# Layer 0 of a two-layer decoder: logits, low-rank and base weights in one product of 648 columns

## The edit

For batches 1 to 6 the 136 and the 512 weight columns lie side by side as 648 columns. Each of the three passes over y multiplies them in two halves of 324: the first half holds logits, low-rank and 188 base columns and goes to one of two PSUM banks in turn, the second half 324 base columns. The low-rank product of the batch before comes after the first pass, and for batches 1 to 6 it is written in two pieces, of 188 and 324 columns. The signal that logits are ready is given after the last pass. Batches 0 and 7 keep separate products; in batch 7 the logits come behind the first base pass and the low-rank product. On VectorE `finish` of the batch before moves ahead of the gates, and for batches 1 to 6 it is two additions.

```diff
--- before.py
+++ after.py
@@ -129,11 +129,15 @@
 
         return [w[:, WCOLS + at:WCOLS + at + KT * n].rearrange("p (k n) -> p k n", k=KT) for w in (wg_hi, wg_lo)]
 
-    base_hi, base_lo = borrowed(0, D)
-    yT_hi, yT_lo = borrowed(KT * D, 128)
+    WIDE = NLG + D
+    HALF = WIDE // 2
+    CUT = HALF - NLG
+    wide_hi, wide_lo = borrowed(0, WIDE)
+    base_hi, base_lo = wide_hi[:, :, NLG:WIDE], wide_lo[:, :, NLG:WIDE]
+    lg_hi, lg_lo = wide_hi[:, :, 0:NLG], wide_lo[:, :, 0:NLG]
+    yT_hi, yT_lo = borrowed(KT * WIDE, 128)
     base_raw = keep["base_raw"]
     lg_raw = own["junk"][:, :, :].rearrange("p h n -> p (h n)")[:, 0:KT * NLG].rearrange("p (k n) -> p k n", k=KT)
-    lg_hi, lg_lo = borrowed(KT * D + KT * 128, NLG)
     lb_hi, lb_lo = [w.rearrange("p k n -> p (k n)") for w in borrowed(KT * D + KT * 128 + KT * NLG, D // KT)]
     lowT_hi, lowT_lo = [w.rearrange("p k n -> p (k n)") for w in borrowed(KT * D + KT * 128 + KT * NLG + D, 128 // KT)]
 
@@ -160,7 +164,9 @@
     p_y = b_kv
     p_yT = bank[0][:, 0:512].rearrange("p (k n) -> p k n", k=KT)
     p_r = [bank[1][:, 0:512], b_y]
-    p_lg = b_o[:, 0:256]
+    joined = range(1, B - 1)
+    p_front = [b_q if n % 2 else b_o for n in range(B)]
+    p_lg = [p_front[n][:, 0:NLG] for n in range(B - 1)] + [bank[0][:, 840:840 + NLG]]
     p_t = bank[0][:, 512:640]
     p_t_last = b_o[:, 256:384]
     wb = bank[0][:, 768:768 + E0]
@@ -374,7 +380,9 @@
         def gates(n, before=None, between=None, after=None):
 
 
-            logits = p_lg[:, E0 * R0:NLG]
+            logits = p_lg[n][:, E0 * R0:NLG]
+            if before is not None:
+                finish(n - 1, before)
             wait_alone(dve, s_tick_dve, (s_lg, n + 1))
             V.max(v8[:, :], logits).then_inc(s_gate, 1)
             dve.wait_ge(s_gate, 8 * n + 1)
@@ -384,8 +392,6 @@
             V.tensor_copy(i8f[:, 0:3], i8[:, 0:3]).then_inc(s_gate, 1)
             if between is not None:
                 between()
-            if before is not None:
-                finish(n - 1, before)
             if after is not None:
                 after()
             dve.wait_ge(s_exp, n + 1)
@@ -402,7 +408,7 @@
             dve.wait_ge(s_gate, 8 * n + 8)
 
             V.scalar_tensor_tensor(out=low.rearrange("p (e r) -> p e r", e=E0),
-                                   in0=p_lg[:, 0:E0 * R0].rearrange("p (e r) -> p e r", e=E0), scalar=pr[:, 0:1],
+                                   in0=p_lg[n][:, 0:E0 * R0].rearrange("p (e r) -> p e r", e=E0), scalar=pr[:, 0:1],
                                    in1=wf[:, :].unsqueeze(2).to_broadcast([128, E0, R0]),
                                    op0=ALU.mult, op1=ALU.mult).then_inc(s_low, 1)
 
@@ -411,6 +417,10 @@
             dve.wait_ge(s_xb, n + 1)
             if not isinstance(n, int) or n > 0:
                 dve.wait_ge(s_st, 16 * n)
+            if n in joined:
+                V.tensor_tensor(x1[:, 0:CUT], p_front[n][:, NLG:HALF], xb[:, slot, 0:CUT], ALU.add)
+                V.tensor_tensor(x1[:, CUT:D], p_r[slot][:, 0:HALF], xb[:, slot, CUT:D], ALU.add).then_inc(s_x1, 1)
+                return
             V.tensor_tensor(x1, p_r[slot][:, :], xb[:, slot], ALU.add).then_inc(s_x1, 1)
 
         def y_parts(n):
@@ -566,6 +576,12 @@
 
         def low_out(n, slot):
             pe.wait_ge(s_ltlo, n + 1)
+            if n in joined:
+                for m, (a, w) in enumerate(((lowT_hi, lb_hi), (lowT_hi, lb_lo), (lowT_lo, lb_hi))):
+                    PE.matmul(p_front[n][:, NLG:HALF], a, w[:, 0:CUT], start=False, stop=(m == 2), skip_group_check=True)
+                    mm = PE.matmul(p_r[slot][:, 0:HALF], a, w[:, CUT:D], start=False, stop=(m == 2))
+                mm.then_inc(s_r, 1)
+                return
             product(p_r[slot][:, :], [((lowT_hi, lowT_lo), (lb_hi, lb_lo))], start=False).then_inc(s_r, 1)
 
         def x1_turn(n):
@@ -588,19 +604,37 @@
                 project_kv()
             if n > 0:
                 low_turn(n - 1)
-            if n == 0:
-                pe.wait_ge(s_wlo, 1)
             pe.wait_ge(s_ylo, n + 1)
-            product(p_lg[:, 0:NLG], [((yT_hi[:, k, :], yT_lo[:, k, :]), (lg_hi[:, k, :], lg_lo[:, k, :]))
-                                     for k in range(KT)]).then_inc(s_lg, 1)
-            if n == 0:
-                pe.wait_ge(s_whi, 3)
+            if n in joined:
+                for m, (a, w) in enumerate(((yT_hi, wide_hi), (yT_hi, wide_lo), (yT_lo, wide_hi))):
+                    if m == 1:
+                        if n == 1:
+                            pe.wait_ge(s_wlo, 4)
+                        low_out(n - 1, 1 - slot)
+                    for k in range(KT):
+                        PE.matmul(p_front[n][:, 0:HALF], a[:, k], w[:, k, 0:HALF], start=(m == 0 and k == 0),
+                                  stop=(m == 2 and k == KT - 1))
+                        mm = PE.matmul(p_r[slot][:, 0:HALF], a[:, k], w[:, k, HALF:WIDE], start=(m == 0 and k == 0), stop=False)
+                mm.then_inc(s_lg, 1)
+                mm = None
             else:
-                if n == 1:
-                    pe.wait_ge(s_wlo, 4)
-                low_out(n - 1, 1 - slot)
-            product(p_r[slot][:, :], [((yT_hi[:, k, :], yT_lo[:, k, :]), (base_hi[:, k, :], base_lo[:, k, :]))
-                                      for k in range(KT)], stop=False, second=(s_wlo, 3) if n == 0 else None).then_inc(s_base_mm, 1)
+                pairs = [((yT_hi[:, k, :], yT_lo[:, k, :]), (base_hi[:, k, :], base_lo[:, k, :])) for k in range(KT)]
+                if n == 0:
+                    pe.wait_ge(s_wlo, 1)
+                else:
+                    for k in range(KT):
+                        PE.matmul(p_r[slot][:, :], yT_hi[:, k, :], base_hi[:, k, :], start=(k == 0), stop=False)
+                    low_out(n - 1, 1 - slot)
+                product(p_lg[n], [((yT_hi[:, k, :], yT_lo[:, k, :]), (lg_hi[:, k, :], lg_lo[:, k, :]))
+                                  for k in range(KT)]).then_inc(s_lg, 1)
+                if n == 0:
+                    pe.wait_ge(s_whi, 3)
+                    product(p_r[slot][:, :], pairs, stop=False, second=(s_wlo, 3))
+                else:
+                    for a, w in ((yT_hi, base_lo), (yT_lo, base_hi)):
+                        for k in range(KT):
+                            mm = PE.matmul(p_r[slot][:, :], a[:, k, :], w[:, k, :], start=False, stop=False)
+                    mm.then_inc(s_base_mm, 1)
             if n > 0:
                 x1_turn(n - 1)
             if n == B - 2:
@@ -619,7 +653,7 @@
         return (lambda: low_turn(B - 1)), (lambda: low_out(B - 1, 1)), (lambda: x1_turn(B - 1)), (lambda: pe.wait_ge(s_xtlo, B))
 
     def base_read(pool):
-        pool.wait_ge(s_base_mm, B)
+        pool.wait_ge(s_base_mm, 1)
 
     def batches_done(pool):
         pool.wait_ge(s_x1, B)
```

## The program it belongs to

```python
def _L0_ffn_ref(x, gate_w, base_w, base_b, lora_A, lora_B):
    gate_logits = jnp.einsum('bsd,ed->bse', x, gate_w)
    weights, selected = jax.lax.top_k(gate_logits, 2)
    weights = jax.nn.softmax(weights, axis=2)
    result = jnp.einsum('bsd,od->bso', x, base_w) + base_b
    w_full = jnp.sum(jax.nn.one_hot(selected, 8) * weights[..., None], axis=2)
    low = jnp.einsum('bsd,erd->ebsr', x, lora_A)
    lora_out = jnp.einsum('ebsr,eor,bse->bso', low, lora_B, w_full)
    return result + 2.0 * lora_out

y = jnp.einsum('bsi,boi->bso', x, L0_cond_weight[itok_B_3_7])
x = x + _L0_ffn_ref(y, ...)
x = x + _L1_ffn_ref(_L1_cond_ref(x, ...), ...)
```

## Baseline

| | |
|---|---|
| median of 3 runs | 1238.61 us (1237.19 to 1240.08) |
| profiled execution, its own time | 1239.64 us |
| its span | 1237.4 us |
| PE busy | 1225.3 us, 99% |
| DVE busy | 859.6 us, 69% |
| ACT busy | 720.3 us, 58% |
| POOL busy | 675.3 us, 55% |
| chain that ended last | PE 96%, DVE 1%, ACT 1%, DMA 1% |

### Profiler output for the unedited kernel

The page is one execution under the profiler, slowest core; times in us unless marked ns, Lnnn a source line. Parts: engine busy times, 40 slices in busy tenths (PEclk is TensorE's granted clock), DMA queues, the critical chain, the costliest instruction groups (busy, mean ns, idle before and its releaser), DMA issues.

```text
span 1237.4 us, 32486 instructions
## 1 busy us (share of the span) xinstructions
PE 1225.3 (99%) x7162; PEld 1056.0 (85%) x7162; DVE 859.6 (69%) x2203; ACT 720.3 (58%) x1953; POOL 675.3 (55%) x741
## 2 busy tenths in 40 slices
PE   8999999999999999999999999999999999999998
PEld 4778888888888888888888888888888888888887
DVE  4656677676677676677676677676676776776665
ACT  3336656666655666655666655666665666555622
POOL 0546566655566655566655566655566655566300
PEclk9999999999999999999999999999999999999999
DMA  8965434344334344333334333334333434334301
GB/s 276 340 189 151 114 89 113 106 112 109 109 92 114 106 111 111 109 92 111 108 110 113 99 101 108 111 106 117 99 101 107 113 106 117 90 109 106 90 23 46
DMA packets 216778, 143.31 MB, mean 116 GB/s; under 512 B 163875, under 2 KB 177324, under 8 KB 216756
## 3 DMA queue, kind: packets, MB, share of 16 engines
q1 hardware_dynamic: 191476, 77.31, 24.7%
q10 hardware_dynamic: 20160, 48.96, 11.2%
q0 software_dynamic: 5120, 16.78, 4.9%
HBM read 134.43 MB, written 8.53 MB: 116 GB/s over the span
## 4 chain that ended last, share of the span: by engine, by line
PE 96%; DVE 1%; ACT 1%; DMA 1%; SPq 0%; POOL 0%; issue 0%; ACTq 0%; POOLq 0%
PE b_o L1178 18%; PE bank L1150 18%; PE b_y L1165 14%; PE b_q L1123 14%; PE bank L1171 12%; PE b_kv L1112 7%; PE b_q L1133 2%; PE b_kv L560 2%; PE b_o L768 1%; PE bank L549 1%; PE bank L740 1%; PE b_y L549 1%; DMA junk<-in_lgT 1%; PE b_o L549 1%; PE b_kv L1130 1%
## 5 line engine op out<-in xcount | busy, mean ns | idle before, releaser
L1304 ACT ACTIVATE P<-P,nb,rstd 128x640 f32<-128x640 f32 x252 | 231.7, 920 | 324.6 <-DVE nb L1432 318.1
L1426 DVE CUSTOM_DVE_ANT_0 P<-bank,mask 128x640 f32<-128x640 f32 x256 | 211.0, 824 | 121.8 <-PE bank L1150 114.4
L1280 ACT ACTIVATE pT_hi<-bank 128x512 fp32r<-128x512 f32 x320 | 179.5, 613 | 58.9 <-PE bank L1171 58.9
L1408 DVE TENSOR_TENSOR pT_lo<-bank,pT_hi 128x512 fp32r<-128x512 f32 x320 | 201.6, 675 | 1.4 <-ACT pT_hi L1280 1.4
L1534 POOL TENSOR_TENSOR oT_lo<-oT,oT_hi 128x512 fp32r<-128x512 f32 x64 | 82.5, 1289 | 196.2 <-ACT oT_hi L1284 196.1
L1171 PEld LDWEIGHTS bank<-ident,P 128*128 128x128 f32 x1280 | 146.4, 140 | 36.3 <-ACT P L1304 18.3
L1171 PE MATMUL bank<-ident,P 128*128 128x128 f32 x1280 | 174.4, 275 | 0.7 <-ACT P L1349 0.7
L1178 PE MATMUL b_o<-pT_hi,v_hi 128*128 128x512 f32 x320 | 138.3, 432 | 1.3 <-DVE pT_lo L1408 1.3
L1123 PE MATMUL b_q<-wg_hi,xT 128*128 (+1 forms) x512 | 138.2, 391 | 0.0
L1178 PE MATMUL b_o<-pT_lo,v_hi 128*128 128x512 f32 x320 | 126.3, 395 | 0.0
L1178 PE MATMUL b_o<-pT_hi,v_lo 128*128 128x512 f32 x320 | 125.6, 393 | 0.0
(11 more groups left out here) (243 smaller groups left out, 2661.2 us busy)
## 6 DMA issues: line engine op xcount, KB each, us to landing
xT<-x1T_dram ACTq DMA_DIRECT2D x62, 512.0 KB, 4.2
wg_raw<-in_wg SPq DMA_DIRECT2D x71, 320.0 KB, 4.1
raw<-in_kT SPq DMA_DIRECT2D x1024, 16.0 KB
bc<-rden_dram SPq DMA_DIRECT2D x64, 256.0 KB, 3.1
mask<-mask_dram ACTq DMA_DIRECT2D x62, 160.0 KB, 4.4
adapter<-in_loraT SPq DMA_DIRECT2D x5, 1024.0 KB, 7.1
x1T_dram<-base_raw ACTq DMA_DIRECT2D x8, 512.0 KB, 4.6
adapter<-in_xT SPq DMA_DIRECT2D x8, 256.0 KB, 9.2
```

The lines of the kernel that those rows point to most:

```text
L1280: A.activation(pT_hi[:, k % NPT], bank[(k % 4) // 2][:, 512 * (k % 2):512 * (k % 2) + 512], ACT.Copy).then_inc(s_pth, 1)
L1304: A.activation(P[:, h], P[:, h], ACT.Exp, bias=nb[:, h:h + 1], scale=rstd[:, par, h:h + 1], accum_out=den[:, h:h + 1]).then_inc(s_ex, 1)
L1408: V.tensor_tensor(pT_lo[:, k % NPT], bank[(k % 4) // 2][:, 512 * (k % 2):512 * (k % 2) + 512], pT_hi[:, k % NPT].bitcast(F32), ALU.subtrac ...
L1426: V.tensor_tensor_reduce(out=halves(P[:, h]), in0=bank[h % 2][:, :].rearrange("p (t n) -> p t n", t=2)[:, :, 0:NKEY // 2], in1=halves(mask ...
```

## Measured

New time over old: 1.0071, so slower.

The changed kernel took 1247.49 us (median; 1246.31 to 1247.55) against 1239.09 us (1237.19 to 1240.08) for the kernel before beside it: 8.4 us slower, ratio 1.0071, 95% interval 1.0059 to 1.0082. The profiled execution took 1247.48 us, with a span of 1245.2 us.

The account below looks back on a forecast made before the run. TensorE was taken to set the pace in layer 0, with VectorE preparing in its shadow. The terms -2.6 + 5.0 + 1.2 gave about +3.6 to +4 us, so 1242.4 us, range 1238.0 to 1246.0.

Parts of the forecast that it names:

- the size of these waits: Layer 0, batches 2 to 5: new TensorE stalls for y's low part, 1.3 us in batch 3, 4.5 to 6 us in all.
- The saving of the joined product: Layer 0, six batches: products of 4.9 us per batch become an estimated 4.4 us, saving about 2.6 us in all.
- The mechanism: Layer 0: maximum starts some 0.3 us behind the x1 transposes, VectorE's work slides 3.5 us, TensorE stalls for y's low part.
- The turn into layer 1: Batch 7: logits wait behind seven more 512-column products, 1.6 us, delaying the rotation ahead of layer 1 by 1.2 us.
- The way to the other side: x1 addition out of the gate chain, tables clear of GpSimd: stalls vanish, saving stays, 1236.5 us; chance of faster 0.07.

## Review

### Why the prediction had the direction right and the size wrong

The main cause of the 8.4 us (1247.49 against 1239.09): the joined product signals the logits behind its last pass, so VectorE's gates, rope tables and the two low-part subtractions behind them end after TensorE has run out of work. TensorE waited four times, 8.0 us in all, and ran at half clock behind one of these waits. With the half that holds the logits multiplied first, and all else as in the change, the kernel took 1239.21 us against 1238.27 for the kernel before. The step of the prediction that failed is the size of these waits, forecast at 4.5 to 6 us, and a cost that it left out, the half clock behind a wait: 1242.4 us were forecast.

- **The saving of the joined product**, put at 2.6 us, was right: steps took 8.76 instead of 9.22 us wherever nothing waited, 2.6 us over six batches. (The prediction's own rounded terms, 4.9 us a batch before and 4.4 after, would give 3.0.) With the rope tables made ahead of the logits, batch 7 in its old order and the page numbers of the keys read earlier, the changed kernel kept 1.0 us of it in the time (ratio 0.9989, interval 0.9980 to 0.9998); there one wait of 1.0 us was left, behind a store.
- **The mechanism**, that the maximum would begin 0.3 us behind the x1 transposes and TensorE would wait for y's low part in four batches, was right: 0.33 us, and four waits.
- **The size of these waits** is the term that was mis-sized: 4.5 to 6 us were forecast, 8.0 measured (1.7, 2.5, 2.5, 1.4). The prediction slid the old chain by 3.5 us as one rigid piece: the tables' end 4.5 us past the x1 transposes, a wait of 1.3 us in batch 3. But GpSimd's work slid as well. Its low part of a chunk of layer 1's weights starts when ScalarE has copied the chunk, and that stands behind the gates; so it met the first table in full, and its bias addition met the second. The tables took 1.89 and 1.75 us there instead of 1.35 and 0.68, ended 5.5 us past the transposes, and the wait was 2.5 us. (A slip of 0.1 us lies in it, too: TensorE asked for y's low part 0.03 us behind the start of its transpose at 56.14, not 0.11.) With GpSimd's chunks held back behind the tables, both took 0.68 us and the four waits shrank from 8.0 to 1.7 us, though the logits were as late as in the change; so the size came from the late signal and the overlap together. The Trainium skill, SBUF — State Buffer, section "SBUF: two separate sides", calls the port pair that VectorE and GpSimd share an exclusive lock, held for a whole instruction, which VectorE needs for two inputs from SBUF as the tables have; the trace agrees: a table instruction that began at 52.30 ended 0.55 us after GpSimd's, which ran from 52.10 to 53.64, and its 1.89 us are nearly three times the 0.67 to 0.68 us that such a table took alone.
- **The clock** was no term at all. Behind the second wait the granted clock fell to 0.50, the lower of its two levels (1.2 instead of 2.4 GHz), and products of 324 columns stood 0.27 instead of 0.15 us apart: 1.5 us. It fell again behind the gap ahead of layer 1: 1.4 us. Both are of the profiled execution, at a mean clock of 0.997; the 0.999 of the changed kernel's other three executions leaves room, by estimate, for one such stretch each. The Trainium skill, TensorE: Matmul & The Clock Gate, section "HAM oscillation — how this bites in real kernels", describes how idle time between bursts of products lets the next burst start at the lower rate; the trace bears this out in part: the products behind the wait began at the full clock and fell to the lower level about 1.0 us later, and of two waits of the same 2.49 us one was followed by it and one was not.
- **The turn into layer 1**, put at 1.2 us, took 1.4. With batch 7 in its old order alone (logits first, then the base products) the kernel took 1245.35 us instead of 1247.49, and the gap between the x1 transposes and layer 1's first transposes was 0.5 us instead of 2.0. Its profiled execution had no half clock behind that gap; that the order decides this is not shown, since its mean clock of 0.999 is that of most executions of the changed kernel.
- **The way to the other side**, 1236.5 us if the waits vanished, missed a second path. With the tables made ahead of the logits the four waits were all but gone, but the kernel took 1240.93 us: the late gates also delay the weight chunks, these the loads queued behind them, and so layer 1's cached keys, for which ScalarE waited 4.1 us ahead of batch 7's y in the profiled execution, the slowest of ten. With batch 7 as before as well it took 1241.19; with the page numbers of the keys read earlier on top, 1237.26.

In the one profiled execution the terms sum to 7.8 us, near the 8.4 of the medians, by luck: its first loads landed 2.1 us earlier than in the trace of the kernel before, a start that varies between executions and belongs to no kernel, and it had a second stretch of half clock (1.4 us) that the other executions seem not to have had.

### What to carry to other kernels

When products are joined, ask which result in them someone is waiting for, and finish that part first: here the order of the same 24 products was worth 8 us, three times what joining them saved. A chain that slides does not slide alone: follow every engine whose work is released by it (here ScalarE's copy, GpSimd's chunk, a load queue) to see what it will then collide with and whom it will starve. And a gap on TensorE may be paid again, at half clock, behind it.

### What the runs showed of the hardware that was not expected

The clock fell behind some gaps and not behind others. In the changed kernel of two equal waits (2.49 us) the first was followed by a half-clock stretch; with only batch 7's order put back, the third wait was and the second wasn't. The gap of 1.4 us ahead of layer 1 was followed by one in the profiled executions of the changed kernel and of the one with GpSimd's chunks held back, and not in that of the kernel that multiplied the logits' half first (10.0 us for the first unit). It also varies between executions of one kernel: of ten with the logits' half first, five had a mean clock of 1.000 and five of 0.999. What decides this was not tried.

Two VectorE instructions with both operands in SBUF took 1.89 and 1.75 us beside GpSimd instead of 0.67, each ending 0.55 us after GpSimd's instruction, while the low-part subtractions that read PSUM kept 0.67 to 0.69 us throughout, also beside GpSimd (34.39 us, 0.68, beside GpSimd's addition from 34.32 to 35.59).
